# Selective scan: every fourth state's product with its C row on GpSimd instead of VectorE

## The chip, the cores and the metric

The kernel is an audio tower of four layers for a batch of eight sequences, one sequence on each of the 8 cores of one Trainium2 chip; the cores do not talk to each other. The time is that of the slowest core in device microseconds (us). Each core has TensorE (PE in the profile, with PEld for its weight loads), VectorE (DVE), ScalarE (ACT), GpSimd (POOL) and SyncE (SP); SBUF is the on-chip memory, PSUM the banks that TensorE writes.

## The reference

Only the state-space layer ("L1_attn") matters here. With 367 frames, 256 inner channels and 32 states it computes, for each channel d, state s and frame t:

```
dt  = softplus(...)                      # (frames, 256)
dA  = exp(dt * A[d, s])                  # decay
b   = dt * u_conv[t, d] * B[t, s]        # drive
h_t = dA_t * h_(t-1) + b_t               # a scan over the frames
y[t, d] = sum over s of h[t, d, s] * C[t, s]
```

Then y is completed with the skip term, gated, multiplied by W_out, added to the layer's input and normalised. Everything is float32.

## The kernel before, in words

The layers run one after another, each in a block of its own with one instruction stream for each engine; engines wait for each other by counting semaphores only. `selective_scan` (line 989) is the second layer's attention part. The 256 channels lie as two parts of 128 partitions side by side, so a state is one tile of 128 x 734 numbers (2 x 367 frames). After a preparation the 32 states go through a loop that each of the engines runs in its own order, written out by hand:

- TensorE spreads row `st` of B over 128 partitions into PSUM bank 6 (`lanes_b`, line 1045, matmul line 1047), three states ahead; it spreads row `st + 1` of C into bank 7 (`lanes_c`, line 1050, matmul line 1052); and it adds the product tile `hc` of state `st` into banks 4 and 5 with two identity matmuls (line 1071, four passes in the profile), which I call sum `st`. Per state its order is B row `st + 3`, wait for product `st`, C row `st + 1`, sum `st`. There is one bank for C rows: row `st` may be written only when product `st - 1` has read the one before (line 1051).
- ScalarE copies the B row to SBUF (`b_lane`, a ring of three, line 1118) and then writes the decays of the state, two exponentials (lines 1123 and 1124), into one of two PSUM tiles `d_a`; that needs scan `st - 2` to be over.
- GpSimd multiplies `u` by the B row into `h[st % 4]` (line 1138); I call it drive `st`. It waits for the B copy of the state and, as `h` is a ring of four, for product `st - 4`.
- VectorE does scan `st` in place on `h` with the decays (line 1212), then product `st - 1`, `h` times the C row in PSUM, into `hc`, a ring of three (line 1204, `times_c`). A product waits for its scan, for its C row and, for the ring, for the sum three states before it.

`products_ready`, `scanned`, `driven`, `b_copied`, `decays_ready`, `lane_b`, `lane_c` and `summed` count these events.

Of the kernel before, what the change touches and what calls it, by code (L numbers as in the profile page):

```python
# [54 lines left out]
def wait_from(eng, sem, value):  # L55

    if value > 0:
        eng.wait_ge(sem, value)
# [930 lines left out]
def selective_scan(nc, g):  # L989

    parts, states, conv = 2, 32, 4
    DECAY_BANKS, Y_BANKS, B_BANK, C_BANK, DT_BANK, OUT_BANK = (0, 2), (4, 5), 6, 7, 6, 7
    RING = 3
    with ExitStack() as ctx:
        s = Stage(nc, ctx, "ssm")
        a_neg = s.sb("a_neg", [DIM, parts, states])
# [8 lines left out]
        d_a = [g.ps[:, bank:bank + 2, :].rearrange("p b c -> p (b c)")[:, 0:parts * FRAMES] for bank in DECAY_BANKS]  # L1005
        sides = len(d_a)
        b_lane = [s.sb(f"b_lane{p}", [DIM, FRAMES]) for p in range(RING)]
        h = [s.sb(f"h{p}", [DIM, parts, FRAMES]) for p in range(4)]
        hc = [s.sb(f"hc{p}", [DIM, parts, FRAMES]) for p in range(RING)]
        conv_b, w_dt, b_dt, skip = (g.ssm_cols[:, n, :] for n in range(4))  # L1010
# [2 lines left out]
        (proj_ready, proj_read, step, conv_done, silu_done, w_ready, x_ready, dt_row_read, dt_row_ready, astep,  # L1013
         sizes_ready, dt_ready, parts_ready, c_copied, c_step, c_left, c_parts_ready, lane_b, lane_c, b_copied,
         driven, decays_ready, starts_set, scanned, products_ready, summed, skipped, y_ready, out_ready, copied,
         shifted, added) = (s.sem(n) for n in (
             "proj_ready", "proj_read", "step", "conv_done", "silu_done", "w_ready", "x_ready", "dt_row_read",
             "dt_row_ready", "astep", "sizes_ready", "dt_ready", "parts_ready", "c_copied", "c_step", "c_left",
             "c_parts_ready", "lane_b", "lane_c", "b_copied", "driven", "decays_ready", "starts_set", "scanned",
             "products_ready", "summed", "skipped", "y_ready", "out_ready", "copied", "shifted", "added"))  # L1020
        block = ctx.enter_context(nc.Block())

        @block.tensor
        def _(pe):
            norm.tensor(pe)
            pe.wait_ge(g.ssm_loaded, 16 * 8)
            pe.wait_ge(norm.ready, 1)
            for m in range(2 * parts):
                nc.tensor.matmul(g.ps[:, m, 0:FRAMES], g.ssm_w_in[:, m, :], g.normed[:, 0:FRAMES], start=True, stop=True
                                 ).then_inc(proj_ready, 1)  # L1030

            for k in range(parts):
                pe.wait_ge(silu_done, k + 1)
                ins = nc.tensor.matmul(g.ps[:, DT_BANK, 0:FRAMES], g.ssm_w_x[:, k, 2 * states:2 * states + 1].broadcast_to([DIM, DIM]),
                                       uc[:, k, :], start=(k == 0), stop=(k == parts - 1))
            ins.then_inc(dt_row_ready, 1)
            pe.wait_ge(proj_read, 2 * parts)
            pe.wait_ge(w_ready, 1)
            for n in range(2):
                for k in range(parts):  # L1040
                    ins = nc.tensor.matmul(g.ps[0:96, n, 0:FRAMES], w_bc[:, k, n, :, :].rearrange("p a c -> p (a c)"),
                                           uc[:, k, :], start=(k == 0), stop=(k == parts - 1))
                ins.then_inc(x_ready, 1)

            def lanes_b(st):
                wait_from(pe, b_copied, st)
                nc.tensor.matmul(g.ps[:, B_BANK, 0:FRAMES], pick[:, st:st + 1].broadcast_to([96, DIM]),
                                 bc_parts[0][:, :], start=True, stop=True).then_inc(lane_b, 1)

            def lanes_c(st):  # L1050
                wait_from(pe, products_ready, st)
                nc.tensor.matmul(g.ps[:, C_BANK, 0:FRAMES], pick[:, st:st + 1].broadcast_to([96, DIM]),
                                 bc_parts[1][:, :], start=True, stop=True).then_inc(lane_c, 1)

            pe.wait_ge(parts_ready, 1)

            pe.wait_ge(dt_row_read, 2)
            pe.wait_ge(c_copied, 1)
            lanes_b(0)
            lanes_b(1)  # L1060
            pe.wait_ge(c_parts_ready, 1)
            lanes_c(0)
            lanes_b(2)
            for st in range(states):
                if st + 3 < states:
                    lanes_b(st + 3)
                pe.wait_ge(products_ready, st + 1)
                if st + 1 < states:
                    lanes_c(st + 1)
                for k in range(parts):  # L1070
                    ins = nc.tensor.matmul(g.ps[:, Y_BANKS[k], 0:FRAMES], g.ident[:, :], hc[st % RING][:, k, :],  # L1071
                                           start=(st == 0), stop=(st == states - 1))
                ins.then_inc(summed, 1)

            nc.tensor.matmul(g.ps[:, OUT_BANK, 0:FRAMES], g.ident[:, :], g.normed[:, 0:FRAMES], start=True, stop=False)
            pe.wait_ge(skipped, 1)
            for k in range(parts):
                nc.tensor.matmul(g.ps[:, OUT_BANK, 0:FRAMES], g.ssm_w_out[:, k, :], uc[:, k, :], start=False, stop=False)
            for k in range(parts):
                pe.wait_ge(y_ready, k + 1)  # L1080
                ins = nc.tensor.matmul(g.ps[:, OUT_BANK, 0:FRAMES], g.ssm_w_out[:, k, :], dt[:, k, :], start=False,
                                       stop=(k == parts - 1))
            ins.then_inc(out_ready, 1)
            keep_clock(nc, g, IN_NORM)

            pe.wait_ge(copied, 1)
            post.tensor(pe)
            keep_clock(nc, g, AT_END)

        @block.scalar  # L1090
        def _(act):
            done = Steps(act, astep)
            norm.scalar(act)
            act.wait_ge(g.ssm_loaded, 16 * 8)
            for m in range(2 * parts):
                act.wait_ge(proj_ready, m + 1)
                nc.scalar.activation((u if m < parts else gate_z)[:, m % parts, :], g.ps[:, m, 0:FRAMES],
                                     ACT.Copy if m < parts else ACT.Silu).then_inc(proj_read, 1)
            for k in range(parts):
                act.wait_ge(conv_done, k + 1)  # L1100
                nc.scalar.activation(uc[:, k, :], uc[:, k, :], ACT.Silu).then_inc(silu_done, 1)
            done(nc.scalar.activation(a_neg[:, :, :], g.ssm_a_log[:, :, :], ACT.Exp))
            act.wait_ge(dt_row_ready, 1)

            for k in range(parts):
                ins = nc.scalar.activation(small[:, k, :], g.ps[:, DT_BANK, 0:FRAMES], ACT.Abs, scale=w_dt[:, k:k + 1],
                                           bias=b_dt[:, k:k + 1])
            ins.then_inc(dt_row_read, 1)
            act.wait_ge(dt_row_read, 1)
            nc.scalar.activation(small[:, :, :], small[:, :, :], ACT.Exp, scale=-1.0).then_inc(sizes_ready, 1)  # L1110
            act.wait_ge(sizes_ready, 1)
            nc.scalar.activation(lnw[:, :, :], small[:, :, :], ACT.Ln, bias=g.ones[:, 0:1]).then_inc(sizes_ready, 1)
            act.wait_ge(x_ready, 2)
            nc.scalar.copy(bc_rows[1][:, :], g.ps[0:96, 1, 0:FRAMES]).then_inc(c_copied, 1)
            for st in range(states):
                act.wait_ge(lane_b, st + 1)
                wait_from(act, driven, st - RING + 1)
                nc.scalar.copy(b_lane[st % RING][:, :], g.ps[:, B_BANK, 0:FRAMES]).then_inc(b_copied, 1)
                if st == 0:
                    act.wait_ge(dt_ready, 1)  # L1120
                    act.wait_ge(starts_set, 1)
                wait_from(act, scanned, st - sides + 1)
                nc.scalar.activation(d_a[st % sides][:, 0:FRAMES], dt[:, 0, :], ACT.Exp, scale=a_neg[:, 0, st:st + 1])
                nc.scalar.activation(d_a[st % sides][:, FRAMES + 1:], dt[:, 1, 1:], ACT.Exp, scale=a_neg[:, 1, st:st + 1]
                                     ).then_inc(decays_ready, 1)

            act.wait_ge(decays_ready, states)
            post.scalar(act)

        @block.gpsimd  # L1130
        def _(pool):
# [2 lines left out]
            pool.wait_ge(dt_ready, 2)  # L1134
            for st in range(states):
                pool.wait_ge(b_copied, st + 1)
                wait_from(pool, products_ready, st - 3)
                nc.gpsimd.tensor_tensor(h[st % 4][:, :, :], u[:, :, :],  # L1138
                                        b_lane[st % RING][:, :].unsqueeze(1).broadcast_to([DIM, parts, FRAMES]), ALU.mult
                                        ).then_inc(driven, 1)  # L1140

        @block.vector
        def _(dve):
# [54 lines left out]
            place_parts(nc.vector, done, bc_parts[1], bc_mid[1], bc_rest[1]).then_inc(c_parts_ready, 1)  # L1198

            def times_c(st):  # L1200
                dve.wait_ge(scanned, st + 1)
                dve.wait_ge(lane_c, st + 1)
                wait_from(dve, summed, st - RING + 1)
# [989 lines left out]
```

## Time and profile before

| | us |
|---|---|
| runs shown, median of 3 (lowest, highest) | 723.35 (722.58, 749.86) |
| the profiled execution's own time | 716.83 |
| its span on the slowest core, first to last instruction | 714.7 |
| spans of the eight cores | 710.5 to 714.7 |

All durations of rows come from the profiled execution. A row of the timeline gives the start of an instruction from the span's beginning, how long it took, the engine, the line of the kernel, the operation, output <- inputs with their shapes, and, in brackets, how long the engine had been idle before it and which instruction let it go. Consecutive equal instructions are merged (x3). Records of one engine can overlap by some hundredths of a us, so what an instruction costs its queue is read from start to start.

### The profile page before, as it was taken

The page shows a single profiled execution, that of the slowest core. Times are in us where ns is not written, and L with a number is a line of the kernel's source. Part 1 is how long each engine was busy: PE and PEld are TensorE (multiplying, and loading weights), DVE is VectorE, ACT ScalarE, POOL GpSimd, SP SyncE. Part 2 cuts the span into 40 slices and gives each one's busy share as a digit, 9 for nine tenths or more (in the row PEclk, how much of TensorE's full clock was granted, in tenths as well). Part 3 has the DMA queues.
Part 4 walks back from the last instruction along what each step waited for, and adds up shares of the span by engine and source line. Part 5 has one row for each costly group of instructions (what it writes and reads, how often), then busy time and mean ns, then how long its engine had stood idle before and what let it go on. Part 6 is the DMA issues. An engine that isn't in the chain of part 4 may idle for free. (4 is left out here: it accounts for less than half of the span.)

```text
span 714.7 us, 7457 instructions; the slowest of 8 cores (710.5 to 714.7 us)
## 1 busy us (share of the span) xinstructions
PE 547.9 (77%) x2298; PEld 315.2 (44%) x2298; DVE 518.0 (72%) x963; ACT 319.1 (45%) x682; POOL 241.4 (34%) x262
## 2 busy tenths in 40 slices
PE   6776777787777789894377779996999366668997
PEld 3322333343332446552133337785654211126776
DVE  6689999999999985656999993785531797703311
ACT  4356344544510000615456542540223499974542
POOL 6896684593672700201466640220400000000000
PEclk9969999999998959999599999997899855558999
DMA  5400000000000000840000000000700000000000
GB/s 122 119 2 0 0 0 1 0 1 0 0 1 0 0 0 1 232 145 1 1 0 0 1 0 1 1 1 0 238 0 1 0 1 0 1 0 1 1 1 11
DMA packets 8121, 15.89 MB, mean 22 GB/s; under 512 B 3889, under 2 KB 6674, under 8 KB 7314
## 3 DMA queue, kind: packets, MB, share of 16 engines
q1 hardware_dynamic: 8082, 15.42, 7.4%
q8 instruction: 18, 0.29, 0.2%
q14 instruction: 21, 0.17, 0.1%
HBM read 15.23 MB, written 0.19 MB: 22 GB/s over the span
## 5 line engine op out<-in xcount | busy, mean ns | idle before, releaser
L518 PE MATMUL ps<-phz_state,ident 128*128 128x368 f32 x256 | 106.4, 542 | 14.1 <-DVE phz_z L781 13.2
L698 POOL TENSOR_TENSOR phz_state<-phz_u,phz_drive 128x736 f32<-128x736 f32 x64 | 101.4, 1619 | 42.2 <-DVE phz_u L765 39.1
L801 DVE TENSOR_TENSOR_SCAN ps<-ps,phz_state 128x384 f32<-128x384 f32 x128 | 115.4, 948 | 0.1
L518 PEld LDWEIGHTS ps<-phz_state,ident 128*128 128x128 f32 x256 | 48.4, 209 | 50.5 <-issue 27.2
L1790 PE MATMUL ps<-wave_wav,wave_pick 128*32 128x367 f32 x256 | 42.8, 819 | 35.2 <-ACT wave_wav L1814 35.2
L1138 POOL TENSOR_TENSOR ssm_h<-ssm_u,ssm_b_lane 128x734 f32<-128x734 f32 x32 | 51.7, 1620 | 31.8 <-DVE ssm_hc L1204 17.6
L772 DVE TENSOR_TENSOR phz_state<-ps,phz_turn 128x736 f32<-128x736 f32 x64 | 59.2, 925 | 2.2
L1212 DVE TENSOR_TENSOR_SCAN ssm_h<-ps,ssm_h 128x734 f32<-128x734 f32 x32 | 53.7, 1679 | 1.7 <-POOL ssm_h L1138 1.3
L509 PE MATMUL ps<-phz_v_parts,phz_to_lanes 96*128 96x367 bf16 x64 | 21.2, 345 | 42.8 <-DVE phz_u L765 42.8
L1071 PE MATMUL ps<-ssm_hc,ident 128*128 128x367 f32 x128 | 47.0, 492 | 0.0
L1298 PEld LDWEIGHTS ps<-moe_w,moe_hid 128*128 128x128 f32 x384 | 45.2, 192 | 3.8 <-issue 0.5
L1900 POOL MEMSET win_mask<- 128x256 f32 x1 | 0.3, 311 | 137.5 <-issue 137.5
L532 PE MATMUL ps<-phz_z,phz_row_pick 128*128 128x367 f32 (+3 forms) x160 | 46.7, 426 | 0.0
L1298 PE MATMUL ps<-moe_w,moe_hid 128*128 128x128 f32 x384 | 45.4, 275 | 0.3 <-DVE moe_acc L1450 0.3
L1288 PE MATMUL ps<-normed,moe_w 128*128 128x367 f32 x128 | 42.6, 476 | 0.5 <-DVE normed L402 0.5
L130 ACT ACTIVATE phz_prod<-phz_turn 128x32 f32<-128x32 f32 (+1 forms) x192 | 41.8, 308 | 1.0 <-POOL phz_turn L124 0.9
L1341 ACT ACTIVATE moe_hid<-ps,moe_b 128x367 f32<-128x367 f32 x64 | 33.7, 565 | 19.1 <-PE ps L1288 18.2
L765 DVE SCALAR_TENSOR_TENSOR phz_u<-ps,phz_vb,phz_k_rep 128x367 f32<-128x367 f32 x64 | 37.3, 592 | 4.2 <-PE ps L509 4.2
L1790 PEld LDWEIGHTS ps<-wave_wav,wave_pick 128*32 128x32 f32 x256 | 9.6, 159 | 67.3 <-ACT wave_wav L1814 44.2
L509 PEld LDWEIGHTS ps<-phz_v_parts,phz_to_lanes 96*128 96x128 bf16 x64 | 6.0, 98 | 71.5 <-DVE phz_u L765 62.0
L781 DVE TENSOR_TENSOR phz_z<-ps,phz_q_rep 128x368 f32<-128x368 f32 x64 | 34.1, 533 | 3.4 <-PE ps L518 3.4
L602 ACT CAST phz_v_parts<-ps 32x367 bf16<-32x367 f32 x24 | 11.0, 458 | 53.4 <-PE ps L502 42.9
(428 smaller groups left out, 1037.8 us busy)
## 6 DMA issues: line engine op xcount, KB each, us to landing
moe_w<-in_moe_w SPq DMA_DIRECT2D x4, 2048.0 KB
moe_w<-in_moe_w SPq DMA_DIRECT2D x2, 1024.0 KB, 8.5
phz_wk<-in_wk_w SPq DMA_DIRECT2D x1, 512.0 KB, 5.5
phz_wq<-in_wq_w SPq DMA_DIRECT2D x1, 512.0 KB, 6.5
moe_gamma<-in_moe_gamma SPq DMA_DIRECT2D x1, 512.0 KB
moe_b<-in_moe_b SPq DMA_DIRECT2D x1, 512.0 KB
tok_w<-in_tok_kernel SPq DMA_DIRECT2D x1, 256.0 KB, 3.6
ssm_w_in<-in_ssm_w_in SPq DMA_DIRECT2D x1, 256.0 KB, 2.7
```

What stands on the lines that cost most here:

```text
L130: ins = self.nc.scalar.activation(self.products(c, m)[:, :, tile, :], self.turn[:, :, tile, 0:m], ACT.Copy, scale=self.turn[:, c, tile, n ...
L518: ins = nc.tensor.matmul(g.ps[:, Z_BANK, 0:TILES * SPAN].rearrange("p (a c) -> p a c", c=SPAN), g.ident[:, :], state[h % 2][:, part, c, :, ...
L532: ins = nc.tensor.matmul(g.ps[:, ACC_BANK, frames], g.row_pick[:, at:at + DIM], z[h % 2][:, t, frames], start=(first and t == 0), stop=(h ...
L698: ins = nc.gpsimd.tensor_tensor(state[h % 2][:, :, c, :, TERMS:], u[h % 2][:, :, c * SPAN:(c + 1) * SPAN].unsqueeze(1).broadcast_to(shape) ...
L772: tt(state[h % 2][:, :, c, :, TERMS:], scanned_state()[:, :, :, TERMS:], g.turn_tab[pair % TABLES][:, :, side * TILES:(side + 1) * TILES, ...
L801: nc.vector.tensor_tensor_scan(g.ps[:, STATE_BANK + part, 0:SCANNED], decays(h), mine, 0.0, ALU.mult, ALU.add).then_inc(scanned, 1)
L1071: ins = nc.tensor.matmul(g.ps[:, Y_BANKS[k], 0:FRAMES], g.ident[:, :], hc[st % RING][:, k, :], start=(st == 0), stop=(st == states - 1))
L1138: nc.gpsimd.tensor_tensor(h[st % 4][:, :, :], u[:, :, :], b_lane[st % RING][:, :].unsqueeze(1).broadcast_to([DIM, parts, FRAMES]), ALU.mul ...
L1212: nc.vector.tensor_tensor_scan(flat, d_a[st % sides], flat, 0.0, ALU.mult, ALU.add).then_inc(scanned, 1)
L1288: nc.tensor.matmul(g.ps[:, k, 0:FRAMES], w.w1[:, e, k * DIM:(k + 1) * DIM], x[:, 0:FRAMES], start=True, stop=True).then_inc(up_ready, 1)
L1298: ins = nc.tensor.matmul(out, hid[e % 2][:, k, c * DIM:(c + 1) * DIM], w.w2[:, e, k, :], start=(k == 0), stop=(k == inner - 1))
L1790: ins = nc.tensor.matmul(g.ps[group * rows:(group + 1) * rows, SUM_BANK, 0:FRAMES], g.wave_pick[:, part, n * rows:(n + 1) * rows], wav[b % ...
```

## The change

For states 1, 5, 9, ..., 29 (`st % 4 == 1`) the product is no longer VectorE's:

- ScalarE copies the C row of such a state from PSUM to one SBUF tile `c_lane`, at the end of its turn for the state after (after that state's decays, ahead of the next B copy), when the C row is there and GpSimd's product before has been made.
- GpSimd makes the product of state `st - 2` after drive `st`, from `h` and `c_lane`, when scan `st - 2` is over, the copy is made and the `hc` tile is free.
- TensorE's C row after such a state waits for the copy in place of the product. The wait for product `st` moves behind C row `st + 1`; sum `st` waits for it.
- `products_ready` now counts VectorE's 24 products and `pool_products` GpSimd's eight; waits on products are split between the two.

```diff
+    BY_POOL = 4
+
+    def on_pool(st):
+        return st % BY_POOL == 1
+
+    def weighed_by_pool(st):
+
+        return sum(on_pool(m) for m in range(st + 1))
+
+    def wait_products(eng, on_vector, by_pool, st):
+
+        if st >= 0:
+            wait_from(eng, on_vector, st + 1 - weighed_by_pool(st))
+            wait_from(eng, by_pool, weighed_by_pool(st))
...
+        c_lane = s.sb("c_lane", [DIM, FRAMES])
...
             def lanes_c(st):
-                wait_from(pe, products_ready, st)
+                if st and on_pool(st - 1):
+                    pe.wait_ge(c_lane_ready, weighed_by_pool(st - 1))
+                elif st:
+                    pe.wait_ge(products_ready, st - weighed_by_pool(st - 1))
                 nc.tensor.matmul(g.ps[:, C_BANK, 0:FRAMES], pick[:, st:st + 1].broadcast_to([96, DIM]),
...
                     lanes_b(st + 3)
-                pe.wait_ge(products_ready, st + 1)
                 if st + 1 < states:
                     lanes_c(st + 1)
+                wait_products(pe, products_ready, pool_products, st)
                 for k in range(parts):
...
+                if st and on_pool(st - 1):
+                    act.wait_ge(lane_c, st)
+                    wait_from(act, pool_products, weighed_by_pool(st - 1) - 1)
+                    nc.scalar.copy(c_lane[:, :], g.ps[:, C_BANK, 0:FRAMES]).then_inc(c_lane_ready, 1)
...
                 pool.wait_ge(b_copied, st + 1)
-                wait_from(pool, products_ready, st - 3)
+                wait_products(pool, products_ready, pool_products, st - 4)
                 nc.gpsimd.tensor_tensor(h[st % 4][:, :, :], u[:, :, :],
                                         b_lane[st % RING][:, :].unsqueeze(1).broadcast_to([DIM, parts, FRAMES]), ALU.mult
                                         ).then_inc(driven, 1)
+                if st >= 2 and on_pool(st - 2):
+                    pool.wait_ge(scanned, st - 1)
+                    pool.wait_ge(c_lane_ready, weighed_by_pool(st - 2))
+                    wait_from(pool, summed, st - 2 - RING + 1)
+                    nc.gpsimd.tensor_tensor(hc[(st - 2) % RING][:, :, :], h[(st - 2) % 4][:, :, :],
+                                            c_lane[:, :].unsqueeze(1).broadcast_to([DIM, parts, FRAMES]), ALU.mult
+                                            ).then_inc(pool_products, 1)
...
             def times_c(st):
+                if on_pool(st):
+                    return
                 dve.wait_ge(scanned, st + 1)
```

## Rows read from the trace of the kernel before

**Rows 1.** Groups by line, 358 to 418 us: busy, mean ns | idle before.
```profile
L1212 DVE TENSOR_TENSOR_SCAN ssm_h<-ps,ssm_h 128x734 f32<-128x734 f32 x25 | 42.0, 1678 | 1.0 <-POOL ssm_h L1138 1.0
L1138 POOL TENSOR_TENSOR ssm_h<-ssm_u,ssm_b_lane 128x734 f32<-128x734 f32 x25 | 40.4, 1619 | 19.3 <-DVE ssm_hc L1204 16.0 <-ACT ssm_b_lane L1118 3.4
L1071 PE MATMUL ps<-ssm_hc,ident 128*128 128x367 f32 x101 | 35.6, 472 | 0.0
L1204 DVE TENSOR_TENSOR ssm_hc<-ssm_h,ps 128x734 f32<-128x734 f32 x25 | 22.3, 894 | 0.0
```

**Rows 2.** Timeline of one steady state, all engines: start, duration, engine, line.
```profile
371.78 0.89 DVE L1204 TENSOR_TENSOR ssm_hc<-ssm_h,ps 128x734 f32<-128x734 f32 x1
...
372.59 1.68 DVE L1212 TENSOR_TENSOR_SCAN ssm_h<-ps,ssm_h 128x734 f32<-128x734 f32 x1
372.71 1.61 POOL L1138 TENSOR_TENSOR ssm_h<-ssm_u,ssm_b_lane 128x734 f32<-128x734 f32 x1 [0.78 <-DVE ssm_hc L1204]
...
372.82 0.32 PE L1052 MATMUL ps<-ssm_bc_parts,ssm_pick_bf 96*128 96x367 bf16 x1 [0.69 <-DVE ssm_hc L1204]
...
372.98 1.40 PE L1071 MATMUL ps<-ssm_hc,ident 128*128 128x367 f32 x4
...
374.19 0.89 DVE L1204 TENSOR_TENSOR ssm_hc<-ssm_h,ps 128x734 f32<-128x734 f32 x1
374.22 0.32 PE L1047 MATMUL ps<-ssm_bc_parts,ssm_pick_bf 96*128 96x367 bf16 x1
374.57 0.47 ACT L1118 COPY ssm_b_lane<-ps 128x367 f32<-128x367 f32 x1 [0.98 <-PE ps L1047]
374.93 0.58 ACT L1123 ACTIVATE ps<-ssm_dt,ssm_a_neg 128x367 f32<-128x367 f32 x1
375.00 1.68 DVE L1212 TENSOR_TENSOR_SCAN ssm_h<-ps,ssm_h 128x734 f32<-128x734 f32 x1
375.12 1.63 POOL L1138 TENSOR_TENSOR ssm_h<-ssm_u,ssm_b_lane 128x734 f32<-128x734 f32 x1 [0.80 <-DVE ssm_hc L1204]
```

**Rows 3.** Timeline of the loop's first states.
```profile
347.77 1.69 DVE L1212 TENSOR_TENSOR_SCAN ssm_h<-ps,ssm_h 128x734 f32<-128x734 f32 x1 [0.43 <-ACT ps L1124]
...
348.14 4.78 POOL L1138 TENSOR_TENSOR ssm_h<-ssm_u,ssm_b_lane 128x734 f32<-128x734 f32 x3 [1.29 <-ACT ssm_b_lane L1118]
...
349.79 1.69 DVE L1212 TENSOR_TENSOR_SCAN ssm_h<-ps,ssm_h 128x734 f32<-128x734 f32 x1 [0.34 <-POOL ssm_h L1138]
...
352.69 2.65 PE L1071 MATMUL ps<-ssm_hc,ident 128*128 128x367 f32 x4
...
355.14 0.51 PE L1047 MATMUL ps<-ssm_bc_parts,ssm_pick_bf 96*128 96x367 bf16 x1
...
355.69 0.47 ACT L1118 COPY ssm_b_lane<-ps 128x367 f32<-128x367 f32 x1 [3.11 <-PE ps L1047]
```

**Rows 4.** Timeline of the loop's end: the last scan and the last sums.
```profile
423.12 1.68 DVE L1212 TENSOR_TENSOR_SCAN ssm_h<-ps,ssm_h 128x734 f32<-128x734 f32 x1
...
425.92 2.73 PE L1071 MATMUL ps<-ssm_hc,ident 128*128 128x367 f32 x8
```

**Rows 5.** Timeline of TensorE in an earlier layer: matmuls after idle gaps.
```profile
46.44 0.46 PE L509 MATMUL ps<-phz_v_parts,phz_to_lanes 96*128 96x367 bf16 x1 [3.22 <-DVE phz_u L765]
...
64.56 0.33 PE L509 MATMUL ps<-phz_v_parts,phz_to_lanes 96*128 96x367 bf16 x1 [1.72 <-DVE phz_u L765]
...
131.43 0.33 PE L509 MATMUL ps<-phz_v_parts,phz_to_lanes 96*128 96x367 bf16 x1 [1.62 <-DVE phz_u L765]
```

**Rows 6.** Stretches: us, busy of PE, PEld, DVE, ACT, POOL, PEclk, DMA, GB/s.
```profile
44.00:45.00 1.00, 0.00 (x0) 0.00 (x0) 0.97 (x2) 1.00 (x6) 1.00 (x2) 0.50 0.00 0
60.00:65.00 5.00, 2.13 (x6) 0.87 (x6) 4.97 (x11) 2.30 (x11) 2.97 (x4) 1.00 0.00 0
133.00:134.00 1.00, 1.00 (x2) 0.39 (x2) 0.97 (x2) 0.42 (x2) 0.00 (x0) 0.50 0.00 0
```

**Rows 7.** Timeline of VectorE and GpSimd just ahead of the loop.
```profile
345.24 1.61 POOL L1138 TENSOR_TENSOR ssm_h<-ssm_u,ssm_b_lane 128x734 f32<-128x734 f32 x1 [6.24 <-DVE ssm_u L1190]
345.27 1.69 DVE L831 COPY ssm_bc_parts<-ssm_bc_mid 32x367 bf16<-32x367 bf16 x1
```

More of the change, by code:

```diff
@@ L1015, in selective_scan @@
          driven, decays_ready, starts_set, scanned, products_ready, summed, skipped, y_ready, out_ready, copied,
-         shifted, added) = (s.sem(n) for n in (
+         shifted, added, c_lane_ready, pool_products) = (s.sem(n) for n in (
              "proj_ready", "proj_read", "step", "conv_done", "silu_done", "w_ready", "x_ready", "dt_row_read",
@@ L1019, in selective_scan @@
              "c_parts_ready", "lane_b", "lane_c", "b_copied", "driven", "decays_ready", "starts_set", "scanned",
-             "products_ready", "summed", "skipped", "y_ready", "out_ready", "copied", "shifted", "added"))
+             "products_ready", "summed", "skipped", "y_ready", "out_ready", "copied", "shifted", "added", "c_lane_ready",
+             "pool_products"))
         block = ctx.enter_context(nc.Block())
```

## The prediction

> **What bounds the kernel now.** I read the page first, then the groups of instructions inside the scan's loop, then one period of that loop in the timeline, then the loop's two ends, and last TensorE's idle gaps. Only the 32-state loop of the selective scan is touched: it runs from the first scan at 347.8 us to the last sum at 428.65 us [rows 1, 3, 4], 81 of 714.7 us.
>
> In its steady part VectorE is the bound: between 358 and 418 us it has 25 scans (42.0 us) and 25 products (22.3 us), and only 1.0 us of idle time before scans; the same 25 states cost GpSimd 40.4 us [rows 1]. The records overlap a little, so I use start to start: scan to product 1.60 us (372.59 to 374.19), product to scan 0.81 us (to 375.00), together 2.41 us a state and 9.63 us for four (unrounded) [rows 2]. Counting back from state 31 (scan at 423.12) the scan at 372.59 is state 10, and the drive that starts at 372.71 is that of state 11.
>
> Just beneath lies a second chain, and the change goes through it. A product's start is followed 1.04 us later by the next C matmul (371.78 to 372.82), 0.16 us later by the sums, 1.24 us later by the next B matmul (374.22), 0.35 us later by ScalarE's B copy (374.57); the next ScalarE instruction starts 0.36 us after that, the drive 0.55 us after it (375.12), and lasts 1.62 us [rows 2]. Drive 11 ends at 374.32, its scan starts at 375.00: 0.64 us of slack beside a hand-over of 0.04 us. At the start this slack is gone already: with sums at half clock (2.45 us from 352.69 to the B matmul at 355.14, and 0.55 us to the copy) drives come late [rows 3].
>
> **What is removed.** Eight products (states 1, 5, ..., 29) leave VectorE: 0.81 us each from its queue, at most 8 x 0.81 = 6.5 us.
>
> **What is added and where it stands.** Three places, worked as one round of four states from scan 1 = 0, clock full.
>
> 1. ScalarE's copy of C row 1. It stands after the decays of state 2 and *before the copy of B row 3*. Row C1 is made only after product 0 (1.60), so its matmul starts at 1.60 + 1.04 = 2.64, the C copy at 2.99 (+0.35), the B copy of state 3 at 3.35 (+0.36), drive 3 at 3.90 (+0.55); it ends at 5.52. Before, drive 3 started 0.12 us after scan 2, at 2.53 [rows 2]. So it is 1.37 us later and has 0.64 us of slack: scan 3 starts at 5.56 (0.04 us after its drive, as 348.14 + 1.61 = 349.75 and the scan at 349.79 show [rows 3]) against 4.81 before. Had VectorE alone decided, it would start at 4.01.
>
> 2. GpSimd's product 1. Its operands have the form of a drive, so I take the drive's price: 1.62 us, 1.59 us start to start (three in 4.78 us [rows 3]). It stands between drive 3 and *drive 4*: 5.49 to 7.11; drive 4 7.08 to 8.70; scan 4 8.74, against 7.22 before. Product 3 follows at 10.34, scan 5 at 11.15, against 9.63.
>
> 3. TensorE waits for GpSimd's product with its sum 1. Queued behind are the sum itself, B row 5, C row 3, sum 2. Sum 1 starts at 7.11 + 0.15 = 7.26 (0.15 us from a product's end to TensorE's start [rows 2]), B row 5 at 8.50, its copy at 8.85, drive 5 at 9.40 to 11.02, scan 5 not before 11.06: 0.09 us inside the 11.15.
>
> So a round takes 11.15 us instead of 9.63: the 0.81 us saved is swallowed and 1.52 us added, by the chain scan 1, product 0, C matmul, C copy, B copy, drive 3, product 1, drive 4, scan 4, product 3, scan 5.
>
> **Sum at full clock.** Scan 1 stands at 349.79 [rows 3]; seven rounds lead to scan 29: 349.79 + 7 x 11.15 = 427.84, plus 0.2 us because the first C matmul is followed by its copy after 0.55 us, not 0.35. Before it was 423.12 - 4.81 = 418.31: +9.7 us. From scan 29 to scan 31 the same delay costs 5.56 - 4.81 = 0.75 us more. Then sum 29 (7.26), B gone, C row 31 (8.50), sum 30 (8.66), sum 31 (9.90 to 11.30) end 5.74 us after scan 31; before 425.92 + 2.73 = 428.65, 5.53 us after it [rows 4]: +0.2. In all +10.7 us.
>
> **Unknown prices.** GpSimd's product: below, VectorE's 0.89 us, drive 4 no longer late by much, scan 4 at 8.01, a round of 10.42, total 10.7 - 7 x 0.73 = +5.6; above, I allow 2.0 us, as it has three waits, +0.38 a round, total +13.4. The nearest row is the drive. The C copy: nothing to 0.58 us (the longest ScalarE row [rows 2]); I take the B copy's 0.36, same form; the ends move the total by -2.9 and +1.8 us. Added waits that are already met: nothing to 0.04 us each (the hand-over above), some four in a round's chain, at most +1.1 us in seven rounds; no gain is possible, as nothing is taken from those queues. I take nothing.
>
> **TensorE's clock.** After C row 2 (matmul start 4.20, end 4.52) TensorE now stands idle until 7.26: 2.74 us in every round, where the steady loop had 0.69. What such a gap does is not in this loop's rows, so from others: gaps of 1.72 us left the clock at 1.00 (2.4 GHz), a gap of 3.22 us saw it fall to 0.50 (1.2 GHz) within the gap, and once it fell after a gap of 1.62 us [rows 5, 6]. The new gap lies nearer to the ones that lost it. If it falls ahead of sum 1, that takes 2.45 instead of 1.24 us and the copy after B row 5 comes after 0.55 instead of 0.35 us: drive 5 is 1.41 us later, 0.09 us of it covered, so 1.32 us a round. The first round starts at half clock anyway; the other six would pay 7.9 us if it always fell. It came back in the loop before too: the sums took 2.65 us at 352.69 and 1.40 us at 372.98 [rows 2, 3]. I take two to three of six on the slowest core: 2.5 x 1.32 = 3.3 us.
>
> The Trainium skill's page "TensorE: Matmul & The Clock Gate", section "HAM oscillation — how this bites in real kernels", describes loops that lose the full clock in every round because each round ends in a wait. By it all six rounds would pay (the rival "half clock in each" below); by the gaps of 1.72 us none would.
>
> **Forecast:** +10.7 + 3.3 = +14.0 us. On the profiled execution (716.83 us; 2.1 of it outside the span) that is 730.8 us; its median stands 6.5 us higher at 723.35, and a difference inside one stage carries over: 737.4 us, 1.9% more, just under the 2% that a measurement of this kernel can tell from no change.
>
> **Rivals.**
> - *Full clock throughout*: +10.7, 734.1 us. For it: the 1.72 us gaps. Against it: 2.74 is longer.
> - *Half clock in each round's sum 1*: 10.7 + 7.9 = +18.6, 742.0 us. For it: the 3.22 us gap. Against it: TensorE would be busy for four sums of 1.24 to 2.45 us and eight row matmuls in some 12.5 us, enough to come back.
> - *GpSimd catches up*: if drive 4 isn't held (product done in otherwise idle time), scan 4 is due at 5.56 + 2.41 = 7.97 and a round takes 10.38: 10.7 - 7 x 0.77 = +5.3, 728.7 us. Against it: the order of GpSimd's instructions is fixed.
> - *VectorE alone decides*, not slower than before: its scans 2 and 3 follow each other, -0.81 us eight times, 716.9 us. That needs drive 3 to start by 4.01 - 1.66 = 2.35 after scan 1; from that point the copy chain costs nothing. The C copy would have to wait for nothing, yet C row 1 can't start before 2.64.
> - *A shared port*: a small VectorE copy lasted 1.69 us beside a drive that had started 0.03 us earlier [rows 7]; if GpSimd's product held up scan 3 so, scan 3 would start at 7.15, product 2 at 8.75, scan 4 at 9.56: 0.82 us more in each of eight rounds, 14.0 + 6.6 = +20.6, 744.0 us. Against it: scans take 1.68 us with a drive beside them and 1.68 us without (the last, at 423.12) [rows 2, 4].
>
> The Trainium skill's page "SBUF — State Buffer", section "Who interferes with whom", has GpSimd's reads collide with a VectorE instruction that has two inputs in SBUF. The loop's scans and products have one of theirs in PSUM; by that rule the trace agrees.
>
> **How the numbers follow.** Forecast (some rounds at half clock, +12 to +16.5) 0.44; full clock 0.28; half clock in each 0.15; GpSimd catches up 0.06; VectorE alone 0.04; shared port 0.03. 2% is 14.5 us: slower by over 2% is somewhat under half of the forecast's case, the two slow rivals and a little of the full-clock case with dearer waits, 0.42; faster by over 2% has no case, 0.02 for what I don't see; within 2% 0.56. The range 731.5 to 744 us reaches from +8 (full clock, a cheaper copy) to +20.6; it leaves out catching up and VectorE alone below, and more half clock or a product of 2.0 us with it above. The likeliest case's own range is 735.4 to 739.9.
>
> **What would show it.** Right: 24 products left on VectorE, eight of 1.62 us on GpSimd; every fourth and the next scan (3 and 4, 7 and 8, ...) idle some 1.5 us before them behind drives; scans 1 to 5 in 11.2 to 12.5 us; the B copy of states 3, 7, ... directly after a C copy; TensorE idle 2.7 us before the sum of states 1, 5, ..., some of these sums 2.4 us long; the last sum near 439 to 443 us. Wrong: scans 2 and 3 1.60 us apart; GpSimd idle ahead of drive 4; scans longer than 1.68 us; or rounds over 12.6 us, which would mean half clock beyond sum 1.

## The result, and the profile after

The changed kernel takes 740.0 us (median of 4 runs) against 723.19 us before: 1.0232 times the time, with a 95% interval from 1.0207 to 1.0256, 16.8 us more. (Ratios and intervals in this document leave out slow executions, here one of 749.86 us before and one of 753.55 us after.) The prediction said 737.4 us within 731.5 to 744.0. The profiled execution took 739.54 us, its slowest core (core 5) has a span of 737.8 us, the fastest one 726.9.

The groups of instructions by line, 360 to 440 us on core 5, answer to [rows 1]:

```profile
L1091 PE MATMUL ps<-ssm_hc,ident 128*128 128x367 f32 x110 | 52.9, 616 | 14.3 <-POOL ssm_hc L1169 14.3
L1245 DVE TENSOR_TENSOR_SCAN ssm_h<-ps,ssm_h 128x734 f32<-128x734 f32 x27 | 45.5, 1684 | 17.9 <-POOL ssm_h L1162 17.9
L1162 POOL TENSOR_TENSOR ssm_h<-ssm_u,ssm_b_lane 128x734 f32<-128x734 f32 x27 | 43.5, 1612 | 28.6 <-ACT ssm_b_lane L1138 28.6
```

Before, VectorE stood idle 1.0 us in 60 us ahead of its scans. Now it is 17.9 us in 80, all of it behind drives (L1162 is now the drive, L1169 GpSimd's product); GpSimd in turn waits 28.6 us for B copies (L1138). TensorE's sum passes have grown from 472 to 616 ns. The scan itself has not (1678 to 1684 ns). VectorE is no longer the bound: it waits for GpSimd, which waits for ScalarE.

One round in the timeline shows why. This is core 7, from scan 5 (363.13) to scan 9 (374.15), at a granted clock of 1.00; it answers to [rows 2]:

```profile
363.13 1.69 DVE L1245 TENSOR_TENSOR_SCAN ssm_h<-ps,ssm_h 128x734 f32<-128x734 f32 x1 [0.91 <-POOL ssm_h L1162]
...
364.73 0.89 DVE L1237 TENSOR_TENSOR ssm_hc<-ssm_h,ps 128x734 f32<-128x734 f32 x1
365.54 1.68 DVE L1245 TENSOR_TENSOR_SCAN ssm_h<-ps,ssm_h 128x734 f32<-128x734 f32 x1
...
365.68 0.33 PE L1072 MATMUL ps<-ssm_bc_parts,ssm_pick_bf 96*128 96x367 bf16 x1 [1.07 <-DVE ssm_hc L1237]
...
366.05 0.47 ACT L1149 COPY ssm_c_lane<-ps 128x367 f32<-128x367 f32 x1 [1.53 <-PE ps L1072]
366.41 0.47 ACT L1138 COPY ssm_b_lane<-ps 128x367 f32<-128x367 f32 x1
...
366.96 1.60 POOL L1162 TENSOR_TENSOR ssm_h<-ssm_u,ssm_b_lane 128x734 f32<-128x734 f32 x1 [1.71 <-ACT ssm_b_lane L1138]
...
368.53 1.60 POOL L1169 TENSOR_TENSOR ssm_hc<-ssm_h,ssm_c_lane 128x734 f32<-128x734 f32 x1
368.60 1.69 DVE L1245 TENSOR_TENSOR_SCAN ssm_h<-ps,ssm_h 128x734 f32<-128x734 f32 x1 [1.38 <-POOL ssm_h L1162]
...
370.10 1.61 POOL L1162 TENSOR_TENSOR ssm_h<-ssm_u,ssm_b_lane 128x734 f32<-128x734 f32 x1
...
370.27 1.48 PE L1091 MATMUL ps<-ssm_hc,ident 128*128 128x367 f32 x4 [2.71 <-POOL ssm_hc L1169]
...
371.73 1.69 DVE L1245 TENSOR_TENSOR_SCAN ssm_h<-ps,ssm_h 128x734 f32<-128x734 f32 x1 [0.64 <-POOL ssm_h L1162]
```

Read it from top to bottom as the chain of the prediction, in us after the round's first scan, predicted and measured: C row 2.64 and 2.55, C copy 2.99 and 2.92, B copy 3.35 and 3.28, drive 3 3.90 and 3.83, scan 3 5.56 and 5.47, GpSimd's product 5.49 and 5.40, sum 1 7.26 and 7.14, scan 4 8.74 and 8.60, the next round's scan 11.15 and 11.02. (The numbers 1, 3, 4 stand for any round: here they are states 5, 7 and 8.) Before, a round took 9.63 us.

On core 5 the same round, from 375.34 to 387.85, took 12.51 us. First three stretches of it, in the columns of [rows 6], then from its timeline the sum behind TensorE's gap and a later one:

```profile
380.00:383.00 3.00, 0.61 (x2) 0.50 (x2) 2.15 (x2) 1.44 (x4) 3.00 (x3) 0.76 0.01 3
383.00:385.00 2.00, 2.00 (x4) 0.82 (x3) 1.36 (x2) 0.00 (x0) 0.95 (x1) 0.50 0.00 0
386.00:390.00 4.00, 3.54 (x11) 1.64 (x10) 3.07 (x3) 2.51 (x6) 3.22 (x2) 0.81 0.00 0
```

```profile
382.53 2.79 PE L1091 MATMUL ps<-ssm_hc,ident 128*128 128x367 f32 x4 [2.38 <-POOL ssm_hc L1169]
...
387.67 1.68 PE L1091 MATMUL ps<-ssm_hc,ident 128*128 128x367 f32 x4
```

The clock falls to 0.50 (1.2 GHz) at the end of the 2.38 us gap, sum 1 takes 2.79 us instead of the 1.48 us on core 7, and B row 5 comes that much later. And it comes back to 0.81 there, not to 1.00: a sum then takes 1.68 us instead of 1.40.

The starts of scans 1, 5, ..., 29 of all cores give the whole loop (us; S1 to S31 is from scan 1 to the last):

| | first round | the six others | S1 to S31 |
|---|---|---|---|
| before, all cores | 10.6 to 10.8 | 9.62 to 9.64 | 73.2 to 73.4 |
| after, cores 2, 3, 6, 7 (clock up to 1.00) | 12.63 | 11.00 to 12.48 | 86.8 to 88.9 |
| after, cores 0, 1, 4, 5 (clock up to 0.81) | 12.63 | 11.35 to 12.51 | 88.4 to 90.8 |

Behind the last scan (441.10 on core 5) the last eight sum passes run mostly at half clock as well (the clock rises at 447.3) and end at 449.05, 7.95 us after it; before it was 5.53 us [rows 4]:

```profile
444.95 4.10 PE L1091 MATMUL ps<-ssm_hc,ident 128*128 128x367 f32 x8
```

### The profile page after: what moved, and what is told of

It is laid out like the page before. It is cut to its first block and busy times, and to the rows that moved or that the text cites. A ratio compares the mean times of both kernels' runs of the same rounds, so it can differ in the third digit from the quotient of the medians.

```text
span 737.8 us, 7474 instructions; the slowest of 8 cores (726.9 to 737.8 us)
## 1 busy us (share of the span) xinstructions
PE 575.6 (78%) x2298; PEld 331.5 (45%) x2298; DVE 513.8 (70%) x955; ACT 320.7 (43%) x690; POOL 253.2 (34%) x270
## 5 line engine op out<-in xcount | busy, mean ns | idle before, releaser
L518 PE MATMUL ps<-phz_state,ident 128*128 128x368 f32 x256 | 105.0, 536 | 16.6 <-DVE phz_z L781 15.6
L1091 PE MATMUL ps<-ssm_hc,ident 128*128 128x367 f32 x128 | 63.1, 631 | 18.1 <-POOL ssm_hc L1169 18.1
L1245 DVE TENSOR_TENSOR_SCAN ssm_h<-ps,ssm_h 128x734 f32<-128x734 f32 x32 | 53.9, 1684 | 21.6 <-POOL ssm_h L1162 21.2
L1162 POOL TENSOR_TENSOR ssm_h<-ssm_u,ssm_b_lane 128x734 f32<-128x734 f32 x32 | 51.5, 1611 | 38.6 <-ACT ssm_b_lane L1138 32.3
L1091 PEld LDWEIGHTS ps<-ssm_hc,ident 128*128 128x128 f32 x128 | 30.4, 252 | 36.2 <-issue 35.7
```

The source lines that it names most:

```text
L518: ins = nc.tensor.matmul(g.ps[:, Z_BANK, 0:TILES * SPAN].rearrange("p (a c) -> p a c", c=SPAN), g.ident[:, :], state[h % 2][:, part, c, :, ...
L1162: nc.gpsimd.tensor_tensor(h[st % 4][:, :, :], u[:, :, :], b_lane[st % RING][:, :].unsqueeze(1).broadcast_to([DIM, parts, FRAMES]), ALU.mul ...
L1245: nc.vector.tensor_tensor_scan(flat, d_a[st % sides], flat, 0.0, ALU.mult, ALU.add).then_inc(scanned, 1)
```

## The experiments

Twelve kernels ran, in three groups; the kernels of a group ran on one chip and share the runs of the kernel before, whose median was 717.5, 724.0 and 717.0 us there. "Round" is the distance of every fourth scan, the six after the first. The granted clocks named are those after the loop's first states: there every kernel starts at 0.50.

My theory was the chain of the prediction: one copy in ScalarE's queue, one product in GpSimd's, one wait in TensorE's, each pushing the next, and a clock that the last one costs. The rivals were GpSimd's product as the price by itself, a collision of GpSimd and VectorE, and the clock as mere symptom.

**The C copy alone.** ScalarE makes the copies where the change has them, nobody uses them, VectorE makes all products:

```diff
+                if st and on_pool(st - 1):
+                    act.wait_ge(lane_c, st)
+                    nc.scalar.copy(c_lane[:, :], g.ps[:, C_BANK, 0:FRAMES]).then_inc(c_lane_ready, 1)
```

> The kernel before with ScalarE's copies of the C rows of states 1, 5, ..., 29 alone, at the place that the change gives them; nothing but the C row after them and VectorE's product of the state itself waits for them, and all 32 products stay on VectorE. My theory: the copy pushes the next B copy and with it drive 3 back by 1.37 us, of which 0.64 is covered; drive 3 starts 3.90 us after scan 1, scan 3 5.56 us after it instead of 4.81, a round of four states takes 10.38 instead of 9.63 us, TensorE keeps the full clock, and the kernel is 6 us slower (ratio 1.008). Rival (GpSimd's product and the clock carry the whole price, the copy hides in ScalarE's idle time): rounds of 9.63 us, ratio 1.000.

Rounds of 10.36 to 10.38 us on every core, scan 3 at 5.55, clock 1.00 throughout. The two rows show the C copy with the B copy 0.36 us behind it, the third the late drives:

```profile
372.33 0.47 ACT L1135 COPY ssm_c_lane<-ps 128x367 f32<-128x367 f32 x1 [1.99 <-PE ps L1059]
372.69 0.47 ACT L1125 COPY ssm_b_lane<-ps 128x367 f32<-128x367 f32 x1
...
373.24 3.18 POOL L1148 TENSOR_TENSOR ssm_h<-ssm_u,ssm_b_lane 128x734 f32<-128x734 f32 x2 [2.17 <-ACT ssm_b_lane L1125]
```

S1 to S31 grew by 5.0 us, not 6: in the first round drive 3 and 4 were late before too, so nothing is added there. The kernel's ratio is 1.0041 (1.0011 to 1.0072), 3 us where 5 stand in the loop; the rest is within that interval. The rival is out: the copy does not hide, although ScalarE is idle for 1.99 us just before it. ScalarE is idle there because the new copy waits for its C row (TensorE's L1059), and the B copy behind it inherits that wait.

**The product alone.** The kernel before with eight more multiplications on GpSimd where the change has its products:

```diff
+                if st >= 2 and (st - 2) % 4 == 1:
+                    pool.wait_ge(scanned, st - 1)
+                    wait_from(pool, c_lane_ready, st // 4)
+                    nc.gpsimd.tensor_tensor(scratch[:, :, :], u[:, :, :],
+                                            small[:, 0, :].unsqueeze(1).broadcast_to([DIM, parts, FRAMES]), ALU.mult
+                                            ).then_inc(c_lane_ready, 1)
```

> The kernel before with eight additional multiplications of the same shape on GpSimd, at the place where the change has the products of states 1, 5, ..., 29; inputs that nobody writes meanwhile, a result that nobody reads, VectorE still makes all 32 products. My theory: the extra one runs from 4.1 to 5.7 us after scan 1, drive 4 from 5.7 to 7.3 instead of 4.9 to 6.6, scan 4 starts 0.15 us late, a round takes 9.8 us: ratio 1.001 to 1.003. Rival (GpSimd and VectorE collide at a shared port): scan 3 or product 2 lasts or waits 0.8 to 1.6 us longer, ratio 1.01 or more.

```profile
382.93 1.62 POOL L1145 TENSOR_TENSOR ssm_scratch<-ssm_u,ssm_small 128x734 f32<-128x734 f32 x1
```

Rounds of 9.73 us (the first of the six 9.63 to 9.73), 0.10 more than before; ratio 1.0009 (0.9973 to 1.0045). Scan and product of VectorE beside it take 1.68 and 0.89 us as ever. So neither the product by itself nor a shared port is the price. The Trainium skill's page "SBUF — State Buffer", section "Who interferes with whom", lets a GpSimd instruction that reads SBUF collide with a VectorE instruction that has both inputs in SBUF. VectorE's scans and products here have one of theirs in PSUM, so by that rule no collision is due, and the trace agrees.

**The C copy one turn later.** The changed kernel; GpSimd makes the eight products, only the copy's place moves behind the next B copy and decays:

```diff
-                if st and on_pool(st - 1):
-                    act.wait_ge(lane_c, st)
-                    wait_from(act, pool_products, weighed_by_pool(st - 1) - 1)
+                if st >= 2 and on_pool(st - 2):
+                    act.wait_ge(lane_c, st - 1)
+                    wait_from(act, pool_products, weighed_by_pool(st - 2) - 1)
```

> The changed kernel with ScalarE's C copy moved one turn later, behind the B copy and the decays of the state after next; GpSimd still makes the eight products. My theory: drive 3 starts 2.5 us after scan 1 again and scan 3 at 4.2 instead of 5.6; GpSimd's product ends near 5.8, scan 4 starts at 7.4, a round takes 9.8 us, TensorE's gap before sum 1 shrinks from 2.4 to 2.8 us to 1.4 us and the clock mostly holds; against the kernel before ratio 1.002 (0.5 to 3 us slower), so nearly all of the change's 17 us is gone. Rival (GpSimd's product itself is the price: its place in front of drive 4 and TensorE's wait): still 1.015 or more.

Rounds of 9.64 to 9.66 us from the third on (the second 9.33 to 9.66), clock 1.00 on all cores, ratio 0.9976 (0.9951 to 1.0000). This one place was worth the change's 17 us. The waits of core 2, 360 to 415 us, show what is left (total, times, longest):

```profile
POOL ssm_h L1162 <- ACT ssm_b_lane L1138: 10.3, 12, 1.1
...
PE ps L1091 <- POOL ssm_hc L1169: 7.7, 6, 1.3
DVE ssm_h L1245 <- POOL ssm_h L1162: 3.2, 6, 0.6
```

VectorE waits up to 0.6 us in a round for drive 4, behind the product; TensorE's wait for GpSimd's product, 2.4 to 2.7 us in the changed kernel, is 1.3 us, and at that length no core lost the clock.

**Fillers in TensorE's gap.** The changed kernel, and in the gap five small matmuls whose result nobody reads:

```diff
+                if on_pool(st):
+                    pe.wait_ge(b_copied, st + 4 if st + 4 < states else states)
+                    for _ in range(5):
+                        nc.tensor.matmul(g.ps[:, B_BANK, 0:DIM], g.ident[:, :], g.centre[:, :], start=True, stop=True)
```

> The changed kernel with five small matmuls (identity times a 128 x 128 constant, their result in the free B bank, read by nobody) in TensorE's idle gap before the sum of states 1, 5, ..., 29. If the clock that falls in this gap costs what I think (rounds of 12.0 us on the slowest core, 11.0 where the clock stays), rounds after the first take 11.0 to 11.2 us, their sums 1 take 1.40 us, and the kernel is 3 to 5 us faster than the changed one: ratio to the kernel before 1.016 to 1.019. Rival (the clock is a symptom, the chain through the copies alone sets the rounds): ratio unchanged at 1.023. If the fillers themselves run at half clock they end after GpSimd's product and cost up to 0.5 us in a round.

```profile
387.02 1.38 PE L1092 MATMUL ps<-centre,ident 128*128 128x128 f32 x10 [0.72 <-ACT ssm_b_lane L1142]
389.02 1.48 PE L1095 MATMUL ps<-ssm_hc,ident 128*128 128x367 f32 x4 [0.62 <-POOL ssm_hc L1173]
```

On six cores all rounds after the first are 11.01 to 11.03 us, S1 to S31 83.5 to 83.8; on cores 6 and 7, at 0.81 through the whole loop, 11.36 to 11.38. Ratio 1.0173 (1.0123 to 1.0223). The chain without the clock is therefore worth some 10.3 us in the loop (1.3 of it in the first round, of which a part runs at half clock), and the falling clock 3.2 to 7.2 us on top (86.8 to 90.8 against 83.6; up to 2.4 of it is the level of 0.81, by cores 6 and 7 here, 86.0). The clock is a cost of its own, not a symptom. This is shown by the rounds; the kernel's time alone could not show it, as the interval touches that of the changed kernel (1.0207 to 1.0256).

**The product behind drive 4.** The changed kernel with GpSimd's product one drive later (its last one behind the last drive):

```diff
-                if st >= 2 and on_pool(st - 2):
-                    pool.wait_ge(scanned, st - 1)
-                    pool.wait_ge(c_lane_ready, weighed_by_pool(st - 2))
...
+                for m in (st - 3,) if st + 1 < states else (st - 3, st - 2):
+                    if m < 0 or not on_pool(m):
+                        continue
+                    pool.wait_ge(scanned, m + 1)
+                    pool.wait_ge(c_lane_ready, weighed_by_pool(m))
```

> The changed kernel with one edit: GpSimd's product stands behind drive 4 and no longer in front of it; the C copy stays where the change has it. My theory of the three places in one chain: scan 3 stays late (5.5 us after scan 1), scan 4 comes at 7.9 instead of 8.6, but the product ends at 8.7, TensorE starts sum 1 at 8.8 and B row 5 at 10.1, drive 5 ends at 12.6: a round takes 12.6 us instead of 11.0, more with half clock, ratio 1.03 to 1.04. Rival (the product in front of drive 4 is the greater part of the price, TensorE's wait is covered): a round of 10.4 us, ratio 1.01.

```profile
383.80 1.61 POOL L1171 TENSOR_TENSOR ssm_hc<-ssm_h,ssm_c_lane 128x734 f32<-128x734 f32 x1
...
385.56 2.00 PE L1091 MATMUL ps<-ssm_hc,ident 128*128 128x367 f32 x4 [4.28 <-POOL ssm_hc L1171]
```

Scan 3 at 5.48, scan 4 at 7.89 as expected, but rounds of 13.0 to 14.05 us; ratio 1.0393 (1.0349 to 1.0437). TensorE's gap is 4.28 us, and the granted clock falls to 0.50 in it, or within 1.1 us behind it, in all six rounds of every core. With a late B copy there is no good place for the product: in front it holds drive 4, behind it holds TensorE.

**The changed kernel again,** on the second chip, to see whether the clock of 0.81 belongs to one run:

> The changed kernel itself, beside the others on one chip. If TensorE's granted clock of 0.81 on four cores in the changed loop (the other four showed 1.00) is a matter of the chip or the moment and not of the change, rounds at a clock that holds are 11.0 us on more cores and the ratio lies at the low end, 1.018 to 1.022; if it belongs to the change, cores at 0.81 are there again and the ratio is 1.023 or more.

Ratio 1.0221 (1.0152 to 1.0289), six cores at 0.81, two at up to 1.00, rounds from 11.02 to 12.51: the price is the same. The expectation's either-or did not decide anything: 0.81 was there on most cores, yet the ratio lies between the two. As it was also there on some cores in kernels whose TensorE has no gap of over 2 us, the change does not need to be its cause.

**Eight products left out,** the ceiling of what the change can take from VectorE:

```diff
             def times_c(st):
+                if left_out(st):
+                    return
```

> The kernel before with the products of states 1, 5, ..., 29 left out (TensorE adds the tile of the state before once more in their place): eight of the 32 products are not computed. It shows what taking them from VectorE can save at most in this order of work. My theory: drives are the next bound, scan 3 starts 4.19 us after scan 1 (not the 4.01 of VectorE alone), a round takes 9.0 us instead of 9.63: about 5 us faster, ratio 0.993. Rival (VectorE alone decides): rounds of 8.82 us, 6.5 us faster, ratio 0.991.

Rounds of 9.00 us on the two cores at 1.00 and 9.32 on the six at 0.81; ratio 0.9971 (0.9924 to 1.0017). Drives are the next bound, as expected, not VectorE's 8.82. And as drives wait for B rows behind TensorE's sums, this order of work feels a clock of 0.81 by 0.32 us a round. Where VectorE is the bound a round does not feel it, as the next kernel shows.

**B rows four ahead,** in the kernel before:

```diff
+            lanes_b(3)
...
-                if st + 3 < states:
-                    lanes_b(st + 3)
+                if st + 4 < states:
+                    lanes_b(st + 4)
```

> The kernel before with B rows spread four states ahead instead of three, nothing else. In the steady loop VectorE is the bound, so rounds stay at 9.63 us; only the late drives of the first states go, about 1 us: ratio 0.998 to 1.000. It is the control for the next run. Rival (TensorE now waits for the B copies in front of the sums): rounds longer than 9.63 us.

Rounds of 9.62 to 9.65 us, the first one too; S1 to S31 72.2 instead of 73.3. Ratio 1.0004 (0.9964 to 1.0044): 1.1 us less in the loop, not to be seen in the kernel's time. Two of its cores ran at 0.81 and have the same rounds. The kernel as a whole does feel 0.81: these two cores took 719.1 and 718.7 us, the six others 709.0 to 717.5, as the stages behind the loop took about 5 us more on them.

**Copy later and rows ahead,** the edits of those two runs together, the product where the change has it:

> The changed kernel with two edits: the C copy one turn later (as in the run that took the price away) and B rows four states ahead. My theory: drive 3 is early, GpSimd's product starts when the C copy is made, 3.5 us after scan 1, drive 4 ends at 6.7, scan 4 starts 0.3 us late at 6.75, TensorE's gap before sum 1 is under 1 us; a round takes 9.15 us, 4 to 5 us faster than before in all: ratio 0.993 to 0.995. Rival (VectorE is no longer the bound, GpSimd's queue and its copies are, whatever the rows do): rounds stay at 9.64 us, ratio 0.998.

```profile
379.04 3.26 DVE L1246 TENSOR_TENSOR_SCAN ssm_h<-ps,ssm_h 128x734 f32<-128x734 f32 x2
...
380.14 1.61 POOL L1170 TENSOR_TENSOR ssm_hc<-ssm_h,ssm_c_lane 128x734 f32<-128x734 f32 x1 [1.06 <-issue]
...
383.37 1.69 DVE L1246 TENSOR_TENSOR_SCAN ssm_h<-ps,ssm_h 128x734 f32<-128x734 f32 x1 [0.26 <-POOL ssm_h L1163]
```

Rounds of 9.12 to 9.15 us on all cores, scan 4 at 6.74 us with 0.26 us of waiting; ratio 0.9933 (0.9904 to 0.9962). Scans 2 and 3 now run back to back (3.26 us for two). S1 to S31 is 68.2 to 68.5 us, where rows ahead alone gave 72.2: with early drives the change itself saves some 4 us.

**All of it, with the sums apart.** Three runs. In the first the product also stands behind the third drive, and its sum behind the next state's:

```diff
+                for m in () if on_pool(st) else (st, st - 1) if on_pool(st - 1) else (st,):
+                    wait_products(pe, products_ready, pool_products, m)
```

> The changed kernel with every wait that it added moved off the chain: the C copy one turn later, GpSimd's product behind the drive of the third state after (not the second), its sum behind the next state's sum, and B rows four states ahead, so that drives have 2 to 3 us of slack. My theory: drive 4 and 5 end before their scans are due, VectorE alone sets the round at 8.8 to 8.9 us, 5 to 6.5 us faster than before: ratio 0.991 to 0.993. Rival (GpSimd's five instructions of 1.6 us and the waits between them still come late): a round between 9.2 and 9.7 us, ratio 0.996 to 1.000. If TensorE's gap ahead of sum 2 loses the clock, B rows come late and rounds of over 10 us appear.

Rounds of 8.8 to 11.1 us, ratio 1.0063 (1.0027 to 1.0100). The edit did not do what I meant: `wait_products` for state 2 asks for GpSimd's product 1 as well, so sum 2 still stood behind it. With each sum waiting for its own product:

```diff
+                    if on_pool(m):
+                        pe.wait_ge(pool_products, weighed_by_pool(m))
+                    else:
+                        pe.wait_ge(products_ready, m + 1 - weighed_by_pool(m))
```

> The run with all waits moved, in which sum 2 still waited for GpSimd's product 1 (its wait asked for both counters), now with each sum waiting for its own product alone. My theory: sum 2 starts right behind product 2, 6.8 us after scan 1, sum 1 behind it, B and C rows come in time; where the clock holds a round takes 8.83 us (VectorE alone), ratio 0.992; TensorE stands idle for 2 us ahead of sum 2, so on some cores the clock falls there and rounds of 9.5 us and more appear, ratio up to 0.998. Rival (the two sums in one stretch are what makes C row 4 late, not the wait): rounds of 9.8 us as before this edit.

Rounds of 8.81 to 8.86 us where the clock holds and of 9.3 to 10.8 where it doesn't; ratio 1.0008 (0.9971 to 1.0044), poorer than I allowed. The ratio mixes two kinds of execution: the six in which every core's mean granted clock is above 0.86 took 714.1 to 715.7 us (before: 717.0), the five with cores at 0.84 to 0.85 took 722.6 to 725.0.

This is what TensorE does ahead of such a fall on core 4, where the granted clock is 1.00 until 365.7 and then 0.50:

```profile
362.68 0.32 PE L1072 MATMUL ps<-ssm_bc_parts,ssm_pick_bf 96*128 96x367 bf16 x1
364.04 0.33 PE L1064 MATMUL ps<-ssm_bc_parts,ssm_pick_bf 96*128 96x367 bf16 x1 [1.04 <-ACT ssm_b_lane L1143]
364.94 0.33 PE L1072 MATMUL ps<-ssm_bc_parts,ssm_pick_bf 96*128 96x367 bf16 x1 [0.57 <-DVE ssm_hc L1244]
365.11 4.32 PE L1096 MATMUL ps<-ssm_hc,ident 128*128 128x367 f32 x8
```

No gap is longer than 1.04 us: the wait is cut in two by a single row, and the clock falls all the same. With five fillers in the gap, in front of B row 5 (which this moves behind C row 2 as well):

```diff
+                if on_pool(st):
+                    pe.wait_ge(b_copied, min(st + 4, states))
+                    for _ in range(5):
+                        nc.tensor.matmul(g.ps[:, B_BANK, 0:DIM], g.ident[:, :], g.centre[:, :], start=True, stop=True)
+                    if st + 4 < states:
+                        lanes_b(st + 4)
```

> The same as the run with a sum's own wait, with five small matmuls in TensorE's gap ahead of sum 2 (result in the B bank, read by nobody). If the clock is what keeps rounds above 8.83 us there, all rounds are now 8.8 to 8.9 us and the ratio is 0.991 to 0.993; if not, it equals that run within its interval.

```profile
380.99 1.28 PE L1093 MATMUL ps<-centre,ident 128*128 128x128 f32 x10
...
383.27 1.68 DVE L1258 TENSOR_TENSOR_SCAN ssm_h<-ps,ssm_h 128x734 f32<-128x734 f32 x1
...
383.58 2.64 PE L1102 MATMUL ps<-ssm_hc,ident 128*128 128x367 f32 x8
```

From the third round on all are 8.81 to 8.84 us on every core, as they were in the run without fillers where the clock held: VectorE alone, 0.81 us less than before a round, which is what the change was able to give. Scan 4 has no wait, and sums 2 and 1 run at full clock. Ratio 0.9907 (0.9872 to 0.9942), about 6.5 us faster than the kernel before. Between this one and copy later with rows ahead the intervals overlap, and so do the loops: from scan 1 to the end of the last sum 74.2 us here on most cores, 73.8 there and 78.9 in the kernel before. What the shorter rounds give is lost again in the first round, where the fillers run at half clock (10.4 us against 9.3 to 9.6), and in the last sums (6.57 us behind the last scan against 5.47).

## Why the prediction came out as it did

**The bound** was right: VectorE, with a chain of copies and drives 0.64 us beneath it. Taking VectorE's product away gives 0.81 us a round (the last run) only when that chain is moved too.

**ScalarE's copy** was right in place and size: 0.74 us a round alone against the 0.75 predicted.

**GpSimd's product in front of drive 4** was right at its price (1.60 against 1.62 us) and its place. That it costs 0.10 us alone and 0.65 in the chain (11.02 - 10.37) wasn't said, but follows from the same sum: alone it starts at 4.1 us and drive 4 is nearly in time; only the late drive 3 makes it dear. The two prices can't be added; the second depends on the first.

**Rounds at full clock** were predicted as 11.15 and measured as 11.02; the hand-over from VectorE's product to TensorE is 0.95 us, not 1.04, when TensorE has been idle (1.07 us here), which makes 0.09 of the 0.13 us. The sum at full clock was 10.45 us to scan 31 and is 10.3 with fillers.

**The clock** is the term that was mis-sized, at 3.3 us. I took half clock in 2.5 of six rounds, 3.3 us, and 0.2 us for the first. Measured: the first round took 12.63, not 11.35, as its sum 1 ran wholly at half clock (the clock rises at 362.0, behind it), +1.3. That is also over the 12.6 us that I had named as a sign of being wrong. The six others on core 5 sum to 71.9 against 70.2, +1.7: the chain is 0.8 less, half clock in five of the six is worth 3.7 and not 3.3, and the level of 0.81, which I did not have at all, adds 2.1 (rounds of 11.37 and not 11.02, as cores 6 and 7 of the fillers show). The last sums end 2.2 us later than I said. On core 5 that is 5.2 us beyond the prediction at the last sum.

**The kernel's time** shows 16.8 - 14.0 = 2.8 us of that; the medians come from other executions than the two profiles, whose difference is 22.7 us. The two profiles differ in more than the change: no core of the kernel before ever stood at 0.81 in its profile, four of the changed kernel did, and 4.0 us of the slowest cores' difference lie outside the loop. On the second chip, where the mean granted clock of every core and execution is on record, executions with all cores above 0.86 took 717.1 to 717.6 us before and 733.2 (a single one) changed; the others that the ratio counts took 721.6 to 725.5 and 740.4 to 740.9. Like with like the change costs 15.6 us (733.2 against 717.6) to 17.5 us (by the medians of the others), so 14.0 was short by some 2 to 3 us.

That 740.0 lies only just above the 735.4 to 739.9 of my likeliest case is in part luck. From profile to profile the forecast missed by 8.7 us (730.8 against 739.5); the 6.5 us that I added because the median stood that much higher, without asking why, took up most of it. The level of 0.81 would explain them, but the clocks of the executions behind that median are not on record.

**Of the rivals**, a shared port is refuted by the extra multiplications, GpSimd catching up by rounds of 11.02, VectorE alone by scan 3 at 5.47. Full clock throughout is what the fillers made of it (ratio 1.0173). Half clock in each round was true on cores 1 and 4 alone; over all cores the clock fell in 37 of the 48 rounds after the first. For the page of the Trainium skill named in the prediction, "TensorE: Matmul & The Clock Gate", section "HAM oscillation — how this bites in real kernels", the trace agrees as far as a wait in every round goes: with gaps of 2.4 to 2.7 us the clock fell in most rounds, with 4.28 us in all. The loop that the section describes waits some 3 to 5 us each time, so that all six rounds would pay was my stretching of it to a shorter wait.

**Faster, within, slower by 2%**: I gave 0.56 to within 2% and 0.42 to slower; the change is slower by 2.3%, so the less likely of the two came, a little beyond the line that I had put it a little short of.

## What to carry to other kernels

Before work is moved to an idle engine, ask what stands behind it in that engine's queue, and what the moved instruction waits for: idle time of an in-order engine is often a wait, and whatever comes behind a new instruction inherits the new wait. Here the place of one 0.47 us copy decided between 2.3% slower and no loss, and a gain came only when the producers (the B rows) ran one more state ahead. Price the clock with a wait on TensorE: gaps of over 2 us cost a third to a half as much as the chain itself on the cores that reach 1.00 (3.2 to 5.3 us against 10.3), and five small matmuls that nobody reads gave it back. They are not free: with the sums apart the first round, in which TensorE still runs at half clock, grew from 9.4 to 10.4 us with them.

## What the runs showed of the hardware

- A third granted clock: besides 1.00 and 0.50, some cores stood at 0.81 through whole loops, with sums of four passes 1.50 us start to B row instead of 1.24. It comes in pairs of neighbouring cores (0 and 1, 4 and 5 in the changed kernel), and also in a kernel without a gap of over 1 us in its rounds (cores 6 and 7 with B rows ahead). No run here shows what causes it. A round that VectorE bounds doesn't notice (9.62 us at either, with B rows ahead); the whole kernel takes some 7 us more on such a core (719.1 and 718.7 us against a median of 711.4 on the others), so a median in which it is frequent should not be set against one in which it is rare.
- Gaps of TensorE of 2.4 to 2.7 us, a round apart, were enough to lose the full clock in 37 of 48 rounds. Single gaps of 1.3 us (copy later) and 1.5 us (the C copy alone) lost it in none. But the longest single gap does not tell: in the kernels with the sums apart the clock fell in rounds whose longest one was 0.7 to 1.2 us, where waits of 0.4 to 1.2 us followed each other with only a row matmul of 0.32 to 0.36 us between them (core 4 above: 1.04 and 0.57 us).
